# Cross-attention block on one core: running sums of the last head group put ahead of a low-part subtraction on VectorE

## The chip, the core and the metric

One core of a Trainium2 chip runs the whole kernel as one launch. The metric is device time in microseconds (us) of that launch, the median of several runs. The engines are named as the profile names them: PE is TensorE (PEld its weight loads), DVE is VectorE, ACT is ScalarE, POOL is GpSimd, SP is SyncE, whose queue issues nearly all the DMAs here.

## The reference

A transformer block with an attention whose scores are decayed with distance, for 16 batches of 256 rows with 512 features, 16 heads of 32 features, and a hidden layer of 2048:

```
q = x @ Wk.T + bk ; k = ctx @ Wk.T + bk ; v = ctx @ Wv.T + bv      # per head
scores  = q k^T / sqrt(32), masked to the lower triangle
s1      = softmax(scores) ; distcum = cumsum(s1) ; disttotal = sum(s1)
dist    = sqrt(clip((disttotal - distcum) * |i - j|, 0))
effect  = clip(exp(-softplus(gamma) * dist), 1e-5, 1e5)
attn    = softmax(scores * effect, masked)
x1      = layer_norm(x + (attn v) @ Wo.T + bo)
out     = layer_norm(x1 + relu(x1 @ W1.T + b1) @ W2.T + b2)
```

All data are float32. The large products are made on PE as three products of split operands, where an operand is a high part in the fp32r format and a low part, the rest.

## The kernel before, in words

Each engine has its own program, written out by hand in order; the engines meet only at semaphores. There is no scheduler: an instruction whose semaphore is late holds up all that stands behind it on its engine. The work is a software pipeline over batches. `over_batches` runs `first()`, then `step(i, ...)` for i = 2 to 15, then `final()` and one last `step`. A step of number i holds the attention of batch i, the last half of the attention of batch i - 1, the layers behind it, and the feed-forward of batches i - 2 and i - 1. The flag `now` says that batch i exists, `ahead` that batch i + 1 does too, so both are true in steps 2 to 14 and only `now` in step 15.

The attention of a batch goes in four head groups c = 0 to 3. For each of them DVE masks the scores (`mask_scores`, L1298), ACT exponentiates (`first_exp`, L890), DVE makes the running sums and scales them with distance (`running_sums`: the scan L1310, two reciprocals L1315 and L1316, `gz` L1318, eight products L1322), ACT forms the decay (`effect`), DVE multiplies it in (`decayed_scores`, L1328 and L1332), ACT exponentiates again (L910), and PE transposes and multiplies with v. DVE and ACT close a group with `concat` (L1357), `concat_high` (L933) and `concat_low` (L1361).

The feed-forward goes in eight pieces p of 256 hidden features. PE makes `hidden(b, p)` into one bank, ACT applies relu (L978) and rounds to the high part `h_hi` (L988), DVE subtracts to get the low part `h_lo` (`hidden_low`, L1405), and PE multiplies both into the two y banks (`add_hidden`, the groups of L227 to L229 that read `h_hi` and `h_lo`). ACT's relu of piece p + 1 waits until DVE has read the piece before it (`h_lo_ok`), since `h_sb` has one buffer.

At the end of a step PE has in order: `hidden(i - 1, 0)`, `attend(i, 1)`, `queries_keys(i + 1, 0)`, `hidden(i - 1, 1)`, `values(i + 1, 0)` where batch i + 1 has its values made in the step, and `add_hidden(i - 1, 0)`. The values of batches 2 to 5 (`AHEAD`) were made earlier, so steps 2, 3 and 4 have no `values(i + 1, 0)` there, and steps 5 to 14 do. `add_hidden(i - 1, 0)` waits for `h_lo` of that piece. In the same stretch POOL adds the bias of the output projection to the residual rows (`add_bias`, L1715: `u_sb` and `bo_bc` from SBUF) as soon as SP's DMA of these rows has landed.

ACT's order there is `first_exp(i, 3)`, relu and rounding of piece 0, `reciprocals(i, 1)`, half of the second exponentials, `qk_copy`, the other half, relu and rounding of piece 1, `concat_high(i, 1)`, and in steps 5 to 14 the copy of v.

Of the kernel before, what the change touches and what calls it, by code (L numbers as in the profile page):

```python
# [20 lines left out]
def build(nc, x_rows, x_t, ctx_t, wk, bk, wv, bv, wo, bo, gammas, ln1_w, ln1_b,  # L21
# [41 lines left out]
    with ExitStack() as whole:  # L63
# [1181 lines left out]
        def _(dve):  # L1245
# [47 lines left out]
            def mask_scores(i, c, g):  # L1293
                n = NS * c + g
                dve.wait_ge(s_mm, NS * NQ * i + n + 1)
                at = 0
                for b in S_GROUPS[g]:
                    m = nc.vector.tensor_tensor_reduce(  # L1298
                        out=s_sb[:, c % 2, W_AT[b] + 1:W_AT[b] + 1 + WIDTH[b]], in0=s_bank[n % 2][:, at:at + WIDTH[b]],
                        in1=mask[:, 0:WIDTH[b]], scale=1.0, scalar=NEG, op0=ALU.add, op1=ALU.max,  # L1300
                        accum_out=m1[:, c, b:b + 1])
                    at += WIDTH[b]
                m.then_inc(s_ok, 1)
                if g == NS - 1:
                    dve.wait_ge(s_ok, NS * (NQ * i + c + 1))
                    nc.vector.tensor_scalar(nm1[:, c], m1[:, c], -SCALE, None, ALU.mult).then_inc(nm1_ok, 1)  # L1306

            def running_sums(i, c):
                dve.wait_ge(e1_ok, NQ * i + c + 1)
                nc.vector.tensor_tensor_scan(w_sb[:, c % 2], carry[:], w_sb[:, c % 2], 0.0,  # L1310
                                             ALU.mult, ALU.add).then_inc(scan_ok, 1)
                dve.wait_ge(scan_ok, NQ * i + c + 1)

                top = WIDTH[NB // 2]
                nc.vector.reciprocal(zi[:, c, 0:NB // 2], w_sb[:, c % 2, top:QW:PAIR + R])  # L1315
                nc.vector.reciprocal(zi[:, c, NB // 2:NB], w_sb[:, c % 2, PAIR - 1:QW:PAIR]).then_inc(zi_ok, 1)  # L1316
                dve.wait_ge(zi_ok, NQ * i + c + 1)
                nc.vector.tensor_scalar(gz[:, c], zi[:, c], gamma2[:, c:c + 1], None, ALU.mult).then_inc(gz_ok, 1)  # L1318
                dve.wait_ge(gz_ok, NQ * i + c + 1)
                for b in ORDER:  # L1320
                    w = w_sb[:, c % 2, W_AT[b]:W_AT[b] + WIDTH[b]]
                    r = nc.vector.scalar_tensor_tensor(w, w, gz[:, c, SLOT[b]:SLOT[b] + 1], dist[:, 0:WIDTH[b]],  # L1322
                                                       ALU.mult, ALU.mult)
                r.then_inc(r_ok, 1)
# [14 lines left out]
            def totals(i, c):  # L1339
                dve.wait_ge(p_ok, 16 * i + HQ * c + HQ)  # L1340
                nc.vector.reciprocal(z2[:, c], z2[:, c]).then_inc(zi2_ok, 1)
                dve.wait_ge(zi2_ok, 3 * (NQ * i + c) + 1)
                nc.vector.tensor_copy(zi_pair[:, 0], z2[:, c]).then_inc(zi2_ok, 1)
                dve.wait_ge(zi2_ok, 3 * (NQ * i + c) + 2)
                nc.vector.tensor_tensor(zi_pair[:, 1], z2[:, c], zi_pair[:, 0].bitcast(F32),
                                        ALU.subtract).then_inc(zi2_ok, 1)
                dve.wait_ge(zi2_ok, 3 * (NQ * i + c) + 3)
                if c > 0 or i > 0:
                    dve.wait_ge(av_mm, NQ * i + c)
                parts = zi_pair[:].bitcast(F32).rearrange("p n b -> p (n b)")  # L1350
                nc.vector.tensor_tensor(zi_wide[:].rearrange("p n b r -> p (n b) r"),
                                        parts.unsqueeze(2).broadcast_to([P, 2 * NB, R]),
                                        delta[:].unsqueeze(1).broadcast_to([P, 2 * NB, R]), ALU.mult).then_inc(wide_ok, 1)
# [49 lines left out]
            def hidden_low(i, p):  # L1403
                dve.wait_ge(h_hi_ok, NP * i + p + 1)
                nc.vector.tensor_tensor(h_lo[:, p % 2], h_sb[:], h_hi[:, p % 2].bitcast(F32),  # L1405
                                        ALU.subtract).then_inc(h_lo_ok, 1)

            def add_rows(i):
                dve.wait_ge(y_step, NP * i + NP)
                for t in range(RT):  # L1410
                    nc.vector.tensor_tensor(rows[:, i % 2, t], y_bank[t][:], rows[:, i % 2, t], ALU.add).then_inc(y_ok, 1)

            def moments2(i):
                for t in range(RT):
                    dve.wait_ge(y_ok, RT * i + t + 1)
                    nc.vector.bn_stats(bn2[:, t], rows[:, i % 2, t]).then_inc(bn2_ok, 1)
                for t in range(RT):
                    dve.wait_ge(bn2_ok, RT * i + t + 1)
                    nc.vector.bn_aggr(mv2[:, t], bn2[:, t]).then_inc(mv2_ok, 1)
# [93 lines left out]
            def step(i, now, last, ffn, done, ahead):  # L1513

                if last:
                    totals(i - 1, 2)
                if ffn:
                    hidden_low(i - 2, 1)
                if now:
                    mask_scores(i, 0, 0)  # L1520
                    mask_scores(i, 0, 1)
                if last:
                    decayed_scores(i - 1, 3)
                if now:
                    mask_scores(i, 0, 2)
                if ffn:
                    hidden_low(i - 2, 2)
                if done:
                    moments2(i - 3)
                if now:  # L1530
                    running_sums(i, 0)
                if last:
                    concat(i - 1, 2)
                if ffn:
                    hidden_low(i - 2, 3)
                if last:
                    concat_low(i - 1, 2)


                if last:  # L1540
                    totals(i - 1, 3)
                if done:
                    finish_rows(i - 3)
                if now:
                    mask_scores(i, 1, 0)
                    mask_scores(i, 1, 1)
                    decayed_scores(i, 0)
                if ffn:
                    hidden_low(i - 2, 4)
                if now:  # L1550
                    mask_scores(i, 1, 2)
                if last:
                    concat(i - 1, 3)
                    concat_low(i - 1, 3)
                if now:
                    running_sums(i, 1)
                if ffn:
                    hidden_low(i - 2, 5)


                if now:
                    totals(i, 0)
                    mask_scores(i, 2, 0)
                if last:
                    residual(i - 1, 0)
                if now:
                    mask_scores(i, 2, 1)
                    decayed_scores(i, 1)
                if ffn:
                    hidden_low(i - 2, 6)  # L1570
                if last:
                    residual(i - 1, 1)
                    moments1(i - 1)
                if now:
                    mask_scores(i, 2, 2)
                if last:
                    weigh1(i - 1)
                    shift1(i - 1)
                if now:
                    running_sums(i, 2)  # L1580
                    concat(i, 0)
                if ffn:
                    hidden_low(i - 2, 7)


                if now:
                    totals(i, 1)
                    mask_scores(i, 3, 0)
                    mask_scores(i, 3, 1)
                if last:  # L1590
                    rows_low(i - 1, 0)
                if now:
                    concat_low(i, 0)
                if last:
                    rows_low(i - 1, 1)
                if now:
                    decayed_scores(i, 2)
                    mask_scores(i, 3, 2)
                if ahead:
                    inputs_low(i + 1)  # L1600
                if ffn and i <= B:
                    add_rows(i - 2)
                if last:
                    hidden_low(i - 1, 0)
                if now:
                    running_sums(i, 3)
                if now and not ahead:
                    hidden_low(i - 1, 1)
                if now:
                    concat(i, 1)  # L1610
                    concat_low(i, 1)
# [179 lines left out]
```

## Time and profile before

| | |
|---|---|
| median of 3 runs | 1521.49 us (1520.37 to 1522.3) |
| profiled execution | 1522.3 us, span 1520.5 us |
| PE matmul busy | 1463.5 us, 96% of the span |
| PEld weight load busy | 1224.5 us, 81% |
| DVE busy | 1179.5 us, 78% |
| ACT busy | 1020.9 us, 67% |
| POOL busy | 114.0 us, 7% |
| DMA | 337.27 MB, 222 GB/s on average |

The span is that of the profiled execution, from its first to its last instruction; the execution itself is 1.8 us longer. Busy shares are means over a start-up of some 160 us, in which PE waits often, a steady part, and an end of some 100 us. A start time in a row is counted from the start of the span.

### The profile page before, as it was taken

The numbers are of one execution on the slowest core, as the hardware profiler recorded it, in microseconds if no ns is written. First come the engines' busy times: TensorE is split into PE (matmuls) and PEld (weight loads), VectorE is DVE, ScalarE is ACT, GpSimd is POOL, SyncE is SP. The second block draws the span as 40 slices with busy tenths as digits, with TensorE's granted clock in tenths as the row PEclk, the third lists the DMA queues.
The fourth block names the chain that finished last, engine by engine and source line by source line (L and its number), as shares of the span: only waits on it lengthen the run. The fifth ranks groups of instructions, "written<-read, shape, count | busy, mean of one in ns | idle before, by whom it ended". The sixth has DMA issues, their size and how long they took to land.

```text
span 1520.5 us, 34669 instructions
## 1 busy us (share of the span) xinstructions
PE 1463.5 (96%) x13024; PEld 1224.5 (81%) x13024; DVE 1179.5 (78%) x3972; ACT 1020.9 (67%) x2664; POOL 114.0 (7%) x101
## 2 busy tenths in 40 slices
PE   5788899999999999999999999999999999999997
PEld 4456788888888888888888888888888888888886
DVE  6997869887887869688787978878787786968533
ACT  4765767777686766767677767667677676776622
POOL 4113001010000001001010100001010000100000
PEclk9898899999999999999999999999999999999999
DMA  7665657666566556555565655556655556655876
GB/s 278 253 246 194 222 195 261 225 222 235 199 260 223 209 208 210 207 209 209 209 234 195 219 211 209 209 198 230 212 221 194 208 209 208 219 200 194 314 263 253
DMA packets 64998, 337.27 MB, mean 222 GB/s; under 512 B 8384, under 2 KB 9408, under 8 KB 32192
## 3 DMA queue, kind: packets, MB, share of 16 engines
q1 hardware_dynamic: 64256, 335.06, 61.2%
q8 instruction: 104, 1.70, 0.5%
q14 instruction: 62, 0.51, 0.1%
q10 hardware_dynamic: 576, 0.00, 0.0%
HBM read 307.77 MB, written 27.26 MB: 220 GB/s over the span
## 4 chain that ended last, share of the span: by engine, by line
PE 74%; DVE 18%; ACT 3%; DMA 2%; issue 1%; SPq 0%; ACTq 0%; DVEq 0%
PE bank L227 21%; PE bank L229 19%; PE bank L228 19%; PE bank L487 8%; PE bank L501 5%; DVE w_sb L1322 4%; DVE w_sb L1310 4%; PE bank L526 2%; DVE s_sb L1298 2%; DVE w_sb L1332 1%; DVE w_ring L1290 1%; DVE rows L1392 1%; DMA w_ring<-w_split 1%; ACT w_sb L890 1%; PE bank L516 1%
## 5 line engine op out<-in xcount | busy, mean ns | idle before, releaser
L227 PE MATMUL bank<-xt_hi,w_ring 128*128 128x256 f32 x1024 | 299.8, 293 | 3.6 <-DMA w_ring<-w_split 1.8
L229 PE MATMUL bank<-xt_hi,w_ring 128*128 128x256 f32 x1024 | 291.5, 285 | 0.0
L228 PE MATMUL bank<-xt_lo,w_ring 128*128 128x256 f32 x1024 | 291.2, 284 | 0.0
L1298 DVE CUSTOM_DVE_ANT_0 s_sb<-bank,mask 128x256 f32<-128x256 f32 (+7 forms) x512 | 129.5, 304 | 117.2 <-PE bank L487 116.1
L890 ACT ACTIVATE w_sb<-s_sb,nm 128x161 f32<-128x161 f32 (+7 forms) x512 | 164.2, 404 | 79.6 <-DVE nm L1306 79.6
L920 ACT COPY pt_sb<-bank 128x512 f32<-128x512 f32 x192 | 111.6, 581 | 153.1 <-PE bank L501 153.1
L227 PE MATMUL bank<-w_ring,h_hi 128*128 128x512 f32 x512 | 206.7, 404 | 2.0 <-DVE h_lo L1405 1.6
L910 ACT ACTIVATE p_sb<-w_sb,nm 128x32 f32<-128x32 f32 (+7 forms) x512 | 205.7, 405 | 3.0 <-DVE nm L1337 2.9
L227 PEld LDWEIGHTS bank<-xt_hi,w_ring 128*128 128x128 f32 x1024 | 197.5, 193 | 11.4 <-issue 10.8
L229 PE MATMUL bank<-w_ring,h_lo 128*128 128x512 f32 x512 | 200.2, 391 | 0.0
L228 PE MATMUL bank<-w_ring,h_hi 128*128 128x512 f32 x512 | 200.1, 391 | 0.0
L228 PEld LDWEIGHTS bank<-xt_lo,w_ring 128*128 128x128 f32 x1024 | 198.0, 193 | 0.3
L229 PEld LDWEIGHTS bank<-xt_hi,w_ring 128*128 128x128 f32 x1024 | 197.6, 193 | 0.0
L487 PE MATMUL bank<-qk_sb 32*32 32x256 f32 (+7 forms) x4096 | 165.0, 288 | 23.4 <-DVE m L1298 21.0
L1310 DVE TENSOR_TENSOR_SCAN w_sb<-carry,w_sb 128x1160 f32<-128x1160 f32 x64 | 171.7, 2683 | 13.3 <-ACT w_sb L890 13.3
L487 PEld LDWEIGHTS bank<-qk_sb 32*32 32x32 f32 x4096 | 102.2, 105 | 93.7 <-issue 39.4
L1322 DVE SCALAR_TENSOR_TENSOR w_sb<-w_sb,gz,dist 128x160 f32<-128x160 f32 (+7 forms) x512 | 173.8, 412 | 2.3
L978 ACT ACTIVATE h_sb<-bank,b_col 128x256 f32<-128x256 f32 x256 | 106.0, 465 | 76.8 <-PE bank L229 76.7
L1405 DVE TENSOR_TENSOR h_lo<-h_sb,h_hi 128x512 fp32r<-128x512 f32 x128 | 102.1, 798 | 54.2 <-ACT h_hi L988 54.2
L1332 DVE CUSTOM_DVE_ANT_0 w_sb<-w_sb,s_sb 128x160 f32<-128x160 f32 (+7 forms) x512 | 127.8, 316 | 2.2
L501 PE MATMUL bank<-ident,p_sb 128*128 128x128 f32 x768 | 119.1, 278 | 3.9 <-ACT pt_sb L920 3.9
L227 PEld LDWEIGHTS bank<-w_ring,h_hi 128*128 128x128 f32 x512 | 96.2, 188 | 28.7 <-issue 6.8
(134 smaller groups left out, 2940.8 us busy)
## 6 DMA issues: line engine op xcount, KB each, us to landing
w_ring<-w_split SPq DMA_DIRECT2D x252, 1024.0 KB, 4.9
w_split<-w_ring SPq DMA_DIRECT2D x32, 512.0 KB, 4.9
x_raw<-x_t SPq DMA_DIRECT2D x16, 512.0 KB, 3.9
c_raw<-ctx_t SPq DMA_DIRECT2D x16, 512.0 KB, 5.0
u_sb<-x_rows SPq DMA_DIRECT2D x16, 512.0 KB, 6.2
ring_raw<-w SPq DMA_DIRECT2D x32, 256.0 KB, 5.1
out<-rows SPq DMA_DIRECT2D x15, 512.0 KB, 7.1
ahead_c<-ctx_t SPq DMA_DIRECT2D x4, 512.0 KB, 9.4
```

The lines of the kernel that those rows point to most:

```text
L227: nc.tensor.matmul(dst, a_hi, b_hi, start=start, stop=False)
L228: nc.tensor.matmul(dst, a_hi, b_lo, start=False, stop=False)
L229: return nc.tensor.matmul(dst, a_lo, b_hi, start=False, stop=stop)
L487: mm = nc.tensor.matmul(s_bank[n % 2][on, at:at + WIDTH[b]], qk_sb[on, c % 2, 0, R * b:R * b + R], qk_sb[on, c % 2, 1, S - WIDTH[b]:S], st ...
L501: mm = nc.tensor.transpose(pt_bank[:, P * m:P * m + P], p_sb[:, at:at + P], ident[:])
L890: e = nc.scalar.activation(w_sb[:, c % 2, at], s_sb[:, c % 2, at], ACT.Exp, scale=SCALE, bias=nm1[:, c, b:b + 1])
L910: e = nc.scalar.activation(p_sb[:, at:at + WIDTH[b]], w_sb[:, c % 2, W_AT[b]:W_AT[b] + WIDTH[b]], ACT.Exp, scale=SCALE, bias=nm2[:, c, b:b ...
L920: nc.scalar.copy(pt_sb[:, n], pt_bank[:]).then_inc(pt_ok, 1)
L1298: m = nc.vector.tensor_tensor_reduce(out=s_sb[:, c % 2, W_AT[b] + 1:W_AT[b] + 1 + WIDTH[b]], in0=s_bank[n % 2][:, at:at + WIDTH[b]], in1=m ...
L1310: nc.vector.tensor_tensor_scan(w_sb[:, c % 2], carry[:], w_sb[:, c % 2], 0.0, ALU.mult, ALU.add).then_inc(scan_ok, 1)
L1322: r = nc.vector.scalar_tensor_tensor(w, w, gz[:, c, SLOT[b]:SLOT[b] + 1], dist[:, 0:WIDTH[b]], ALU.mult, ALU.mult)
L1332: r = nc.vector.tensor_tensor_reduce(out=w, in0=w, in1=s_sb[:, c % 2, W_AT[b] + 1:W_AT[b] + 1 + WIDTH[b]], scale=1.0, scalar=NEG, op0=ALU. ...
```

## The change

In DVE's program of a step the running sums of head group 3 now stand ahead of the low part of hidden piece 0, in the steps that have both `now` and `ahead` (2 to 14). In step 15 and behind it the order stays. No instruction is added or taken away, no tile or wait changes, and the programs of PE, ACT, POOL and SP are the same.

```diff
@@ DVE, def step(i, now, last, ffn, done, ahead)
                 if ffn and i <= B:
                     add_rows(i - 2)
+                if now and ahead:
+                    running_sums(i, 3)
                 if last:
                     hidden_low(i - 1, 0)
-                if now:
+                if now and not ahead:
                     running_sums(i, 3)
-                if now and not ahead:
                     hidden_low(i - 1, 1)
                 if now:
                     concat(i, 1)
```

On DVE, at the end of step 2, these rows stood in a row (`h_lo` is the low part of hidden piece 0, `e1_ok` says that ACT's first exponentials of group 3 are done, `h_hi_ok` that the high part is):

```order
L1411 TENSOR_TENSOR rows<-bank7,rows 128x512
L1405 TENSOR_TENSOR h_lo<-h_sb,h_hi 128x512 [waits h_hi_ok]
L1310 SCALAR_TENSOR_TENSOR w_sb<-carry,w_sb 128x1160 [waits e1_ok]
L1315 RECIPROCAL zi<-w_sb 128x4 [waits scan_ok]
L1316 RECIPROCAL zi<-w_sb 128x4
L1318 TENSOR_SCALAR gz<-zi,gamma2 128x8 [waits zi_ok]
L1322 SCALAR_TENSOR_TENSOR w_sb<-w_sb,gz,dist 128x160 [waits gz_ok]
```

The scan used to start behind the subtraction. Now the same place on DVE reads:

```order
L1411 TENSOR_TENSOR rows<-bank7,rows 128x512
L1310 SCALAR_TENSOR_TENSOR w_sb<-carry,w_sb 128x1160 [waits e1_ok]
L1315 RECIPROCAL zi<-w_sb 128x4 [waits scan_ok]
L1316 RECIPROCAL zi<-w_sb 128x4
L1318 TENSOR_SCALAR gz<-zi,gamma2 128x8 [waits zi_ok]
L1322 SCALAR_TENSOR_TENSOR w_sb<-w_sb,gz,dist 128x160 [waits gz_ok]
```

The subtraction has left its place between the sums of the rows (L1411) and the scan. It comes back behind the last of the eight products, still on DVE in the changed kernel:

```order
L1322 SCALAR_TENSOR_TENSOR w_sb<-w_sb,gz,dist 128x64
L1322 SCALAR_TENSOR_TENSOR w_sb<-w_sb,gz,dist 128x256
L1322 SCALAR_TENSOR_TENSOR w_sb<-w_sb,gz,dist 128x32
L1405 TENSOR_TENSOR h_lo<-h_sb,h_hi 128x512 [waits h_hi_ok]
L1357 TENSOR_TENSOR cc_sb<-bank3,cc_sb 128x256 [waits zi_row_ok]
L1361 SCALAR_TENSOR_TENSOR cc_lo<-cc_sb,bv_col,cc_hi 128x256 [waits cc_hi_ok]
```

It now has the twelve instructions of the running sums in front of it, and what follows it is what followed them.

## Rows read from the trace of the kernel before

**Rows 1.** One step: length, busy PE, PEld, DVE, ACT, POOL; clock, DMA, GB/s.
```profile
680.00:770.00 90.00, 90.00 (x818) 76.07 (x817) 71.28 (x247) 63.26 (x167) 6.88 (x3) 1.00 0.58 211
```
**Rows 2.** Waits between 270 and 1350 us: total us, times, longest.
```profile
DVE h_lo L1405 <- ACT h_hi L988: 6.5, 12, 0.5
...
PE bank L501 <- ACT pt_sb L920: 0.6, 1, 0.6
```
**Rows 3.** Timeline of DVE, end of step 7 and on: start, duration, instruction.
```profile
686.47 1.28 DVE L1411 TENSOR_TENSOR rows<-bank,rows 128x512 f32<-128x512 f32 x2
688.30 0.69 DVE L1405 TENSOR_TENSOR h_lo<-h_sb,h_hi 128x512 fp32r<-128x512 f32 x1 [0.55 <-ACT h_hi L988]
688.91 2.57 DVE L1310 TENSOR_TENSOR_SCAN w_sb<-carry,w_sb 128x1160 f32<-128x1160 f32 x1
...
691.79 1.92 DVE L1318 TENSOR_SCALAR gz<-zi,gamma 128x8 f32<-128x8 f32 x1
695.99 0.41 DVE L1357 TENSOR_TENSOR cc_sb<-bank,cc_sb 128x256 f32<-128x256 f32 x1
...
713.18 0.23 DVE L1318 TENSOR_SCALAR gz<-zi,gamma 128x8 f32<-128x8 f32 x1
```
**Rows 4.** Timeline of ACT, the same stretch.
```profile
684.33 2.57 ACT L890 ACTIVATE w_sb<-s_sb,nm 128x161 f32<-128x161 f32 x8 [2.03 <-DVE nm L1306]
...
692.21 0.81 ACT L978 ACTIVATE h_sb<-bank,b_col 128x256 f32<-128x256 f32 x2
```
**Rows 5.** Timeline of PE, first matmul of add_hidden(i - 1, 0), steps 2 and 7.
```profile
256.16 0.40 PE L227 MATMUL bank<-w_ring,h_hi 128*128 128x512 f32 x1
...
694.13 0.39 PE L227 MATMUL bank<-w_ring,h_hi 128*128 128x512 f32 x1
```
**Rows 6.** Timeline of POOL, the bias of steps 2, 7 and 11.
```profile
252.44 2.40 POOL L1715 TENSOR_TENSOR u_sb<-u_sb,bo_bc 128x1024 f32<-128x1024 f32 x1 [14.23 <-DMA u_sb<-x_rows]
...
688.92 4.77 POOL L1715 TENSOR_TENSOR u_sb<-u_sb,bo_bc 128x1024 f32<-128x1024 f32 x1 [15.59 <-DMA u_sb<-x_rows]
...
1048.93 2.77 POOL L1715 TENSOR_TENSOR u_sb<-u_sb,bo_bc 128x1024 f32<-128x1024 f32 x1 [15.49 <-DMA u_sb<-x_rows]
```
**Rows 7.** Timeline of DVE beside that bias, step 11.
```profile
1049.35 4.79 DVE L1310 TENSOR_TENSOR_SCAN w_sb<-carry,w_sb 128x1160 f32<-128x1160 f32 x1
```
**Rows 8.** Timeline of DVE, step 15, the low part of hidden piece 1.
```profile
1416.63 0.68 DVE L1405 TENSOR_TENSOR h_lo<-h_sb,h_hi 128x512 fp32r<-128x512 f32 x1
```
**Rows 9.** Timeline of PE from step 15 on; in brackets its idle time.
```profile
1417.37 0.50 PE L227 MATMUL bank<-w_ring,h_hi 128*128 128x512 f32 x1 [1.56 <-DVE h_lo L1405]
...
1474.07 0.36 PE L227 MATMUL bank<-xt_hi,w_ring 128*128 128x256 f32 x1 [1.84 <-DMA w_ring<-w_split]
1474.27 0.28 PE L228 MATMUL bank<-xt_lo,w_ring 128*128 128x256 f32 x1
1474.38 0.28 PE L229 MATMUL bank<-xt_hi,w_ring 128*128 128x256 f32 x1
...
1475.77 0.41 PE L228 MATMUL bank<-xt_lo,w_ring 128*128 128x256 f32 x1
1475.98 0.41 PE L229 MATMUL bank<-xt_hi,w_ring 128*128 128x256 f32 x1
```
**Rows 10.** Waits between 100 and 165 us.
```profile
PE bank L487 <- DVE m L1298: 11.0, 3, 4.9
```
**Rows 11.** Ten us of PE from each restart: length, busy, granted clock, DMA.
```profile
105.60:115.60 10.00, 10.00 (x67) 0.83 0.79 279
124.20:134.20 10.00, 10.00 (x45) 0.71 0.57 192
158.90:168.90 10.00, 9.40 (x76) 0.74 0.97 350
1474.00:1484.00 10.00, 9.93 (x59) 0.83 0.83 321
1417.40:1427.40 10.00, 9.48 (x56) 1.00 0.81 303
```

## The prediction

> **What bounds the kernel now.** I read the busy time by stage first. In a step of the steady part PE is busy for all of 90 us, while DVE has 19 us and ACT 27 us to spare [rows 1]. The waits say the same: between 270 and 1350 us the only entry in which PE's matmuls wait for another engine is 0.6 us, once [rows 2]. So PE sets the pace from step 2 to step 14. Whatever lets DVE finish sooner is worth nothing there, and whatever makes PE wait is paid in full, since PE has no idle time later in which to catch up. The question is therefore when PE needs `h_lo` of piece 0, and when DVE will now have it.
>
> **What the change removes.** DVE stands idle for 0.55 us ahead of `h_lo`, waiting for ACT's `h_hi` [rows 3]; that wait occurs 12 times for 6.5 us in all in the stretch of rows 2. The running sums need only ACT's first exponentials, done at 684.33 + 2.57 = 686.90, before DVE ends its row sums at 686.47 + 1.28 = 687.75 [rows 3, 4]. So in the new order the scan starts at once, at about 687.67 (a following instruction starts some 0.08 us before the listed end of the one ahead, as 688.91 against 688.30 + 0.69 shows), and the 0.55 us of idling go. Since PE, not DVE, sets the pace, I take this as 0.
>
> **What it moves.** `h_lo` now waits for the whole of the running sums, and two things wait for `h_lo`: `add_hidden(i - 1, 0)` on PE, and ACT's relu of piece 1. In step 7 PE starts `add_hidden` at 694.13, which is 5.83 us behind the old start of `h_lo`; in step 2, which has no `values(i + 1, 0)`, it starts at 256.16, some 3 us behind that start [rows 5].
>
> How long do the running sums take? In step 7 from 688.91 to the start of what follows, 695.99: 7.08 us [rows 3]. Only 5.4 us of it is DVE's own work (7.08 less the excess of `gz`, 1.92 us where an undisturbed one takes 0.23 [rows 3], that is 1.69). The excess is POOL's bias. It arrives in the same stretch and shuts DVE out, or is shut out, whichever comes second:
> - Scan first (step 7): POOL starts at 688.92, is listed with 4.77 us instead of 2.40 and ends at 693.69; `gz` ends at 691.79 + 1.92 = 693.71 [rows 3, 6].
> - POOL first (step 11): POOL ends at 1048.93 + 2.77 = 1051.70, and the scan, 4.79 us instead of 2.57, ends at 1054.14, 2.44 us behind it [rows 6, 7].
>
> The old order already pays this stall, but inside 8 us in which nobody needs DVE. In the new order it lies ahead of `h_lo`. The Trainium skill, "SBUF — State Buffer", section "Who interferes with whom", has this as a rule: a DVE instruction with two SBUF inputs and a GpSimd one that reads SBUF exclude each other for a whole instruction, and issue order decides who blocks. The trace agrees (2.44 us above), and by that rule the scan, with its two SBUF inputs, is blocked in the new order as it was in step 11 of the old one.
>
> **When h_lo is ready.** PE starts 0.06 us behind the end of `h_lo`: 1416.63 + 0.68 = 1417.31, then 1417.37 [rows 8, 9]. Two cases follow.
> - Scan first: 7.08 of running sums + 0.69 of `h_lo` + 0.06 = 7.83 us behind the start of the scan. Step 7: 687.67 + 7.83 = 695.50 against 694.13, so PE starts 1.37 us late.
> - POOL first: from POOL's end 2.44 + 2.82 (the rest of the running sums, 5.4 less a scan of 2.57) + 0.69 + 0.06 = 6.01 us. Step 2: POOL starts at 252.44 and ends at 254.84, so PE can start at 260.85 instead of 256.16: 4.69 us late [rows 5, 6].
>
> I worked the other steps in the same way from their own rows; they repeat these patterns. Steps 2, 3, 4 give 4.69, 4.16 and 4.48, together 13.3 us. Steps 6, 8, 10, 14 (POOL first) give 1.67 to 1.88, together 7.0. Steps 5, 7, 9, 11, 12, 13 (scan first) give 1.36 to 1.41, together 8.3. The sum is **28.6 us**. Step 15 already has such a wait, 1.56 us [rows 9], and it stays.
>
> **What lies on top.** A matmul group started cold costs a little: the first one after the wait in step 15 is listed with 0.50 instead of 0.40 us [rows 5, 9]. 13 x 0.11 = 1.4 us.
>
> The clock is the larger item. After the wait of 1.84 us at 1474 the granted clock was 0.83 over the next 10 us, that is 3.4 us at the lower level (1.2 of 2.4 GHz); after the 1.56 us of step 15 it stayed at 1.00 [rows 9, 11]. The three waits of 3.0 to 4.9 us in the start-up (11.0 us together [rows 10]) were followed by 0.83, 0.71 and 0.74: 3.4, 5.8 and 5.2 us, mean 4.8 [rows 11]. In such a stretch matmuls come 0.21 us apart instead of 0.11 to 0.12 [rows 9], so 0.43 to 0.48 of its length is lost; I take 0.45. For the three long waits of steps 2 to 4 that is 3 x 4.8 x 0.45 = 6.5 us. The ten short waits show as 0.2 us less of idle time, since the last matmul drains (in step 15 PE lost 1.75 us for 1.56 listed), so 1.2 to 1.7 us: below the 1.84 after which the clock fell, six of them below the 1.56 after which it did not. I take no fall for them. Both ends: none anywhere gives 0, one behind each of the 13 gives 6.5 + 10 x 3.4 x 0.45 = 21.8 us. By the formula of the Trainium skill, "TensorE: Matmul & The Clock Gate", section "HAM oscillation", a throttled stretch costs half of its length, which would make the three 7.2 us instead of 6.5.
>
> **What waits beside PE.** ACT's relu of piece 1 started at 692.21 [rows 4] and would now start behind `h_lo`, at about 695.4. ACT then waited for DVE's `concat` at 695.99 anyway, so its queue (rounding, `concat_high`, the copy of v) runs about 0.5 us later than before in step 7 and some 1 us later in the steps with POOL first. Behind it stands the copy of transposes that come from PE, which is itself 1.4 us late: hidden, 0. In steps 2 to 4 ACT's delay is about 5 us against PE's 4.2 to 4.7, with the same cover. If this cover is gone, up to 0.5 us a step is added, 6 us, which I keep for the upper end.
>
> **The sum.** 28.6 + 1.4 + 6.5 = 36.5 us. The profiled execution took 1522.3 us with a span of 1520.5; the change adds to the span, so 1522.3 + 36.5 = 1558.8 for that execution, which lies 0.8 us above the median of the runs. Against the median: 1521.5 + 36.5 = **1558 us**, 2.4% slower.
>
> **The rivals.**
> 1. *The waits come, the clock does not fall.* The long waits follow a long stretch of full load, not a start-up with several gaps. Then 30.0 us: 1551.5. Against it: the wait of 1.84 us at 1474 also followed full load, and the clock fell.
> 2. *The clock falls behind the short waits too.* Four of them are nearly as long as the one at 1474. With all ten: 1521.5 + 30.0 + 21.8 = 1573; with the four, 1564.
> 3. *POOL's bias no longer lies in the way* (its DMA lands later or earlier in relation to DVE in the new rhythm). Then `h_lo` is ready 5.4 + 0.69 + 0.06 = 6.15 us behind the start of the scan, in step 7 at 693.8, before PE needs it. Only steps 2 to 4 wait, 2.5 us each, 7.5 in all, and with a short fall of the clock behind some of them about 10: 1531. Against it: the DMA is issued behind the same PE work as DVE's row sums, so both shift together; POOL's start lay in a window from 0.4 us before to 1.4 us behind the end of the row sums in all 13 steps.
> 4. *Faster.* If DVE's queue set the pace at the end of a step (its concat, next mask and decay are what PE waits for), the 0.55 us saved would come through in each of 13 steps: 7.1 us, 1514.3. It decides only if PE reaches `add_hidden` later than 6.7 us behind the old start of `h_lo`; the trace has 5.83 in step 7 and less in step 2 [rows 3, 5].
> 5. *No difference.* The order changes, but PE's wait is made good elsewhere. That needs idle time on PE, of which rows 1 and 2 show none.
>
> **How the numbers follow.** Forecast 0.48, rival 1 0.18, rival 2 0.18, rival 3 0.09, rival 5 0.03, rival 4 0.04. The likeliest case has 1553 to 1564 by itself (0.4 us a step in POOL's arrival is 5 us). The range takes in rivals 1 and 2: 1544 to 1573; rivals 3, 4 and 5 are left out, 0.16. About 0.2% (3 us) can be told from no change; that makes faster 0.03, same 0.03, slower 0.94.
>
> **What would show it.** Right: in the changed trace PE's first matmul that reads `h_hi` at the end of steps 2 to 14 is released by `h_lo` (L1405), with 4 to 4.5 us of idle time in three steps and 1.2 to 1.7 us in ten; the waits list has 13 such entries with 26 us; the granted clock drops behind the first three; DVE's idle time in front of L1405 is gone; the 90 us steps become about 91.5 us long. Wrong: PE without a wait there in steps 5 to 14 (POOL's bias elsewhere, rival 3); low clock in the middle of the span (rival 2); or PE idle time released by other lines (L501, L487), which would mean that the delay on ACT is not covered.

## The result, and the profile after

The changed kernel takes 1555.38 us (median of 4 runs, 1555.12 to 1556.75) against 1521.89 us before: ratio 1.0223, 95% interval 1.0205 to 1.0241. It is 33.5 us slower. The forecast was 1558 with a range of 1544 to 1573. The profiled execution has a span of 1556.7 us, 36.2 us more than the 1520.5 before.

The page of the changed kernel: its first lines, the shares of the chain that ended last, and one of its groups (line, instruction, busy us, mean ns, idle time just ahead and what ended it):

```profile
span 1556.7 us, 34669 instructions
...
PE 1470.5 (94%) x13024; PEld 1226.4 (79%) x13024; DVE 1179.4 (76%) x3972; ACT 1021.6 (66%) x2664; POOL 122.8 (8%) x101
...
PE 60%; DVE 30%; ACT 5%; DMA 2%; issue 2%; POOL 0%; SPq 0%; POOLq 0%; ACTq 0%; DVEq 0%
...
L227 PE MATMUL bank<-w_ring,h_hi 128*128 128x512 f32 x512 | 211.3, 413 | 28.5 <-DVE h_lo L1405 27.9
```

The number of instructions is the same, and DVE and ACT are as busy as before. What is new is in the last row: PE's first group that reads `h_hi` has 28.5 us of idle time ahead of it, 27.9 of it ended by `h_lo`. In the chain that ended last DVE has 30%; it had 18%.

The waits of the changed kernel between 270 and 1390 us (total us, times, longest):

```profile
ACT h_sb L978 <- DVE h_lo L1405: 40.3, 12, 3.6
...
PE bank L227 <- DVE h_lo L1405: 21.7, 12, 4.4
...
ACT cc_hi L933 <- DVE cc_sb L1357: 10.1, 24, 0.5
```

The first two are new. The third is a wait that shrank; in the kernel before, between 270 and 1350 us, it was

```profile
ACT cc_hi L933 <- DVE cc_sb L1357: 43.6, 36, 3.3
```

so most of what ACT now waits for `h_lo` it used to wait for `concat`, a little further on in its queue. The 12 waits of DVE for `h_hi` [rows 2] have gone, as the forecast had it, and PE has 12 waits in their place (the thirteenth, of step 2, lies ahead of this stretch).

Step 7, the answer to [rows 3 to 6]: DVE, POOL, ACT and PE in their timelines.

```profile
709.46 1.28 DVE L1411 TENSOR_TENSOR rows<-bank,rows 128x512 f32<-128x512 f32 x2
710.66 4.57 DVE L1310 TENSOR_TENSOR_SCAN w_sb<-carry,w_sb 128x1160 f32<-128x1160 f32 x1
...
718.05 0.68 DVE L1405 TENSOR_TENSOR h_lo<-h_sb,h_hi 128x512 fp32r<-128x512 f32 x1
```
```profile
710.39 2.40 POOL L1716 TENSOR_TENSOR u_sb<-u_sb,bo_bc 128x1024 f32<-128x1024 f32 x1 [14.07 <-DMA u_sb<-x_rows]
```
```profile
718.83 0.84 ACT L978 ACTIVATE h_sb<-bank,b_col 128x256 f32<-128x256 f32 x2 [3.52 <-DVE h_lo L1405]
...
720.23 0.51 ACT L933 ACTIVATE cc_hi<-cc_sb,bv_col 128x256 fp32r<-128x256 f32 x1
```
```profile
718.79 0.50 PE L227 MATMUL bank<-w_ring,h_hi 128*128 128x512 f32 x1 [1.51 <-DVE h_lo L1405]
```

The scan starts 0.08 us before the listed end of the row sums (710.74), with no idle time. POOL had come first here (710.39), so the scan is listed with 4.57 us and ends at 715.23, 2.44 us behind POOL's end at 712.79. `h_lo` ends at 718.73, and PE starts 0.06 us later. PE had waited 1.51 us.

What stands behind these waits is in the ten us that follow each of them (length, PE busy with its count, granted clock, DMA share, GB/s); the rows of steps 2, 3, 4, 5 and 6:

```profile
260.18:270.18 10.00, 10.00 (x72) 0.75 0.28 107
351.34:361.34 10.00, 10.00 (x66) 0.70 0.31 112
443.26:453.26 10.00, 10.00 (x65) 0.69 0.27 105
534.96:544.96 10.00, 10.00 (x91) 1.00 0.48 165
626.86:636.86 10.00, 10.00 (x91) 1.00 0.46 152
```

In steps 2 to 4 the clock is at 0.75, 0.70 and 0.69: 5.0, 6.0 and 6.2 us of the ten at the lower level, mean 5.7. PE gets 65 to 72 matmuls done in that time instead of 91. In the ten steps from 5 on it stays at 1.00.

Where the time went is plainest in the length of a step, taken from the start of one `queries_keys(i, 0)` on PE to the next. A length holds the wait of one step. Means, in us:

| kernel | the three with the waits of steps 2 to 4 | the nine with those of steps 5 to 13 |
|---|---|---|
| before | 85.00 | 90.11 |
| changed | 91.74 | 91.73 |
| new order in steps 2 to 4 alone | 91.12 | 90.10 |
| new order in steps 5 to 14 alone | 85.09 | 91.71 |
| changed, bias late | 88.77 | 90.12 |
| changed, with filler | 88.86 | 91.74 |
| changed, filler and bias late | 87.41 | 90.12 |
| old order, bias late | 85.11 | 90.14 |
| scan alone ahead of `h_lo` | 86.33 | 90.13 |
| the same in steps 5 to 14 alone | 85.08 | 90.14 |

Changed less before: 3 x 6.74 = 20.2 us and 10 x 1.62 = 16.2 us (step 14 taken like the nine), together 36.4, where the spans differ by 36.2.

The three long steps can be cut in three stages by the start times of PE's matmuls: from `queries_keys(i + 1, 0)` to the first matmul of `add_hidden(i - 1, 0)`, from there to the next group that reads `h_hi`, and the rest. Means of the three, in us:

| kernel | up to `add_hidden` | up to the next group | the rest |
|---|---|---|---|
| before | 5.76 | 8.34 | 70.91 |
| changed | 10.18 | 11.03 | 70.53 |
| changed, bias late | 8.23 | 10.02 | 70.52 |
| changed, with filler | 9.91 | 8.42 | 70.53 |
| changed, filler and bias late | 8.56 | 8.29 | 70.56 |
| new order in steps 2 to 4 alone | 10.19 | 10.45 | 70.49 |
| scan alone ahead of `h_lo` | 7.41 | 8.43 | 70.49 |

The first column holds the wait, and the second what the low clock and the restart cost behind it. In the third column 0.38 us a step come back in the changed kernel.

### The profile page after: what moved, and what is told of

The parts are those of the page before. It is cut to its first block, busy times and chain, and to the rows that moved or that the text cites. A ratio compares the mean times of both kernels' runs of the same rounds, so it can differ in the third digit from the quotient of the medians.

```text
span 1556.7 us, 34669 instructions
## 1 busy us (share of the span) xinstructions
PE 1470.5 (94%) x13024; PEld 1226.4 (79%) x13024; DVE 1179.4 (76%) x3972; ACT 1021.6 (66%) x2664; POOL 122.8 (8%) x101
## 4 chain that ended last, share of the span: by engine, by line
PE 60%; DVE 30%; ACT 5%; DMA 2%; issue 2%; POOL 0%; SPq 0%; POOLq 0%; ACTq 0%; DVEq 0%
PE bank L227 17%; PE bank L229 15%; PE bank L228 15%; PE bank L487 7%; DVE w_sb L1322 7%; DVE w_sb L1310 6%; PE bank L501 4%; DVE w_sb L1332 2%; DVE s_sb L1298 2%; DVE gz L1318 1%; DVE rows L1392 1%; PE bank L526 1%; ACT w_sb L899 1%; ACT w_sb L897 1%; DVE c_lo L1258 1%
## 5 line engine op out<-in xcount | busy, mean ns | idle before, releaser
L227 PE MATMUL bank<-w_ring,h_hi 128*128 128x512 f32 x512 | 211.3, 413 | 28.5 <-DVE h_lo L1405 27.9
L920 ACT COPY pt_sb<-bank 128x512 f32<-128x512 f32 x192 | 111.6, 581 | 179.1 <-PE bank L501 179.1
L228 PE MATMUL bank<-w_ring,h_hi 128*128 128x512 f32 x512 | 203.0, 397 | 0.0
L1310 DVE TENSOR_TENSOR_SCAN w_sb<-carry,w_sb 128x1160 f32<-128x1160 f32 x64 | 178.6, 2790 | 13.1 <-ACT w_sb L890 13.1
L1405 DVE TENSOR_TENSOR h_lo<-h_sb,h_hi 128x512 fp32r<-128x512 f32 x128 | 87.5, 684 | 47.2 <-ACT h_hi L988 47.2
```

The costliest lines, as they stand in the source:

```text
L227: nc.tensor.matmul(dst, a_hi, b_hi, start=start, stop=False)
L228: nc.tensor.matmul(dst, a_hi, b_lo, start=False, stop=False)
L920: nc.scalar.copy(pt_sb[:, n], pt_bank[:]).then_inc(pt_ok, 1)
```

## The experiments

All are compared with the kernel before on the same chip, whose medians there were 1521.3 to 1522.1 us.

**1. POOL's bias later.**

```diff
 # POOL, step(i)
                 if last and now:
+                    pool.wait_ge(h_lo_ok, NP * (i - 1) + 1)
                     add_bias(i)
```

> The changed kernel, but POOL's bias addition (L1716) waits until h_lo of hidden piece 0 has been written, so POOL and DVE no longer meet between the row sums and h_lo. Theory (POOL's stall of some 1.7 to 2.4 us is part of the delay of h_lo): h_lo is ready about 6.15 us behind the start of the scan; steps 5 to 14 have no PE wait at add_hidden(i - 1, 0), steps 2 to 4 keep about 2.3 us of idle time each. Some 1528 to 1534 us, against 1555.4 for the changed kernel. Rival (the length of the running sums alone does it): the ten waits of 1.2 to 1.6 us stay and only some us are won, above 1545.

Measured: 1531.42 us, ratio 1.0069 (1.0054 to 1.0084). In step 6 of this kernel, DVE and POOL:

```profile
610.10 2.56 DVE L1310 TENSOR_TENSOR_SCAN w_sb<-carry,w_sb 128x1160 f32<-128x1160 f32 x1
...
615.49 0.68 DVE L1405 TENSOR_TENSOR h_lo<-h_sb,h_hi 128x512 fp32r<-128x512 f32 x1
```
```profile
616.25 2.40 POOL L1716 TENSOR_TENSOR u_sb<-u_sb,bo_bc 128x1024 f32<-128x1024 f32 x1 [20.27 <-DVE h_lo L1405]
```

The scan takes 2.56 us, and `h_lo` ends 6.07 us behind its start. The steps from 5 on are as long as in the kernel before (90.12), and PE has no wait there. The rival falls: the running sums alone would have met the deadline of the ten steps; the 1.7 to 2.1 us of POOL's exclusion (from the start of the scan to the end of `h_lo` it is 7.7 to 8.2 us in the changed kernel) made them miss it. Steps 2 to 4 still wait 2.3 us each, and behind each of the three the clock was at 0.83 for ten us:

```profile
259.92:269.92 10.00, 10.00 (x84) 0.83 0.53 190
348.70:358.70 10.00, 10.00 (x84) 0.83 0.54 189
437.44:447.44 10.00, 10.00 (x84) 0.83 0.52 186
```

**2 and 3. The new order in part of the steps.** The condition of the moved call, once as

```diff
-                if now and ahead:
+                if now and ahead and i + 1 in AHEAD:
                     running_sums(i, 3)
```

and once with `not in AHEAD`; the other steps keep the old order.

> The new order in steps 2, 3 and 4 alone, the old one in all others. Theory: three PE waits of 4.0 to 4.4 us of idle time and three stretches at the lower clock, 19 to 21 us over the kernel before: 1541 to 1543. Rival (the ten short waits carry most of the loss, or the long ones are made good later): under 1535.

Measured: 1539.74 us, ratio 1.0126 (1.0109 to 1.0144), 17.7 us over the kernel before. A little under the 19 to 21 of the forecast; in the profiled execution the lengths add 18.4. PE waits 4.33, 3.95 and 4.48 us, as in the changed kernel, but the clock came back sooner on the mean, behind the second and third of them (the first stretch was longer):

```profile
259.67:269.67 10.00, 10.00 (x67) 0.72 0.30 105
351.04:361.04 10.00, 10.00 (x85) 0.85 0.36 119
441.69:451.69 10.00, 10.00 (x76) 0.77 0.28 105
```

That is 5.6, 3.0 and 4.6 us at the lower level, mean 4.4 instead of the 5.7 of the changed kernel. These lengths are shorter by 0.62 us (91.12 against 91.74), and 0.58 of it lies in the stage behind `add_hidden`: 0.45 us for each us less at the lower level. How long the clock stays low behind one and the same wait thus differs from run to run; what decides it is not tested.

> The new order in steps 5 to 14 alone. Theory: ten PE waits of 1.2 to 1.6 us, no fall of the clock, 14 to 17 us over the kernel before: 1536 to 1539; together with the run that changes steps 2 to 4 alone it adds up to the whole loss of 33.5 to 36. Rival (the clock falls behind short waits as well): 1545 or more, and low clock in the middle of the span. Rival (short waits are absorbed): under 1526.

Measured: 1538.32 us, ratio 1.0113 (1.0098 to 1.0128), 16.3 us over the kernel before, ten waits of 1.18 to 1.57 us, and the clock at 1.00 from 250 us to 1400. The two parts add up: 17.7 + 16.3 = 34.0 against 33.5 for the whole. So neither part is absorbed by the other, and no cost hangs on the change as a whole. Step 15, which has the old order, had a wait of 2.24 us for `h_lo` in this run, and the clock stayed at 1.00 behind it.

**4. Work in place of waiting.** Twelve matmuls on PE ahead of `add_hidden(i - 1, 0)` in steps 2 to 4, whose result nobody reads:

```diff
 # PE, step(i), behind hidden(i - 1, 1)
+                if ahead and i + 1 in AHEAD:
+                    pe.wait_ge(qk_ok, NQ * i + 5)
+                    for k in range(KT):
+                        three_passes(pj_bank[:], c_hi[:, k, 0:P], c_lo[:, k, 0:P], wv_hi[:, k], wv_lo[:, k],
+                                     k == 0, k == KT - 1)
                 if last:
                     add_hidden(i - 1, 0)
```

> The changed kernel with 12 matmuls more on PE in steps 2, 3 and 4, just ahead of add_hidden(i - 1, 0), into the free projection bank; nobody reads their result (the output stays the same). They fill about 2.8 us of the 4.2 to 4.7 us in which PE waits, and leave 1.2 to 1.7 us of idle time. Theory (part of the loss is the clock that falls behind the long waits): h_lo comes when it did, the clock no longer falls there, and the kernel gets 5 to 7 us FASTER than the changed one though it does more: 1549 to 1551. Rival (the wait itself is the whole cost): no difference, 1555.

Measured: 1548.96 us, ratio 1.0184 (1.0169 to 1.0199), 6.4 us faster than the changed kernel with 36 matmuls more. The ten us behind the waits of steps 2, 3 and 4, and the first of them on PE:

```profile
260.67:270.67 10.00, 10.00 (x91) 1.00 0.45 157
349.50:359.50 10.00, 10.00 (x91) 1.00 0.48 158
438.33:448.33 10.00, 10.00 (x91) 1.00 0.45 152
```
```profile
260.67 0.50 PE L227 MATMUL bank<-w_ring,h_hi 128*128 128x512 f32 x1 [1.18 <-DVE h_lo L1410]
```

The idle time is 1.18 us instead of 4.42, and the clock stays. The rival falls: waiting was not the whole cost.

The lengths differ by 91.74 - 88.86 = 2.88 us a step, but not all of this is the clock. `h_lo` came 0.27 us earlier on the mean (first column of the stages), since POOL's bias came second in all three steps here and first in steps 2 and 4 of the changed kernel. The rest is the clock by itself: 11.03 - 8.42 = 2.60 us a step, over a mean of 5.7 us at the lower level, so 0.46 of such a stretch was lost. By these profiled executions the filler saves 8.6 us, by the medians 6.4: the changed kernel's profiled execution lay 3.1 us above its median. How much the low clock costs in its other executions is therefore not shown.

**5. The same with the old order, a control.** The bias waits as in experiment 1, in the kernel before.

> The kernel before (old order) with POOL's bias waiting for h_lo of hidden piece 0, the control for the run that does the same in the new order. Theory: POOL's stall costs nothing in the old order, since nobody waits for DVE there; no difference, 1520 to 1524. Rival (taking POOL off DVE is a gain of its own, which would explain part of the 24 us won in the new order): 1518 or less.

Measured: 1522.21 us, ratio 1.0002 (0.9992 to 1.0011). The exclusion itself has not gone in this run. The bias now starts behind `h_lo` and meets the scan and `gz`, as in step 7:

```profile
691.14 4.61 POOL L1715 TENSOR_TENSOR u_sb<-u_sb,bo_bc 128x1024 f32<-128x1024 f32 x1 [15.75 <-DVE h_lo L1405]
```
```profile
693.85 1.92 DVE L1318 TENSOR_SCALAR gz<-zi,gamma 128x8 f32<-128x8 f32 x1
```

So the control shows that to make the bias late wins nothing by itself in the old order, not what a kernel without any exclusion would take. That the exclusion costs nothing there follows from PE, which between steps 2 and 14 of the kernel before waits 0.8 us in all. It became a cost when it came to lie ahead of a result that PE waits for.

**6 and 7. Half of the move.** In `running_sums`, directly behind the scan, with (i - 1, 0) handed in for head group 3 (the changed calls are left out here):

```diff
+                if between is not None:
+                    hidden_low(*between)
                 dve.wait_ge(scan_ok, NQ * i + c + 1)
```

Once in steps 2 to 14, once in 5 to 14 alone.

> Half of the move, in steps 2 to 14: the scan stands ahead of h_lo, the rest of the running sums behind it. Theory (a deadline: PE needs h_lo 6.5 us behind the end of the row sums in steps 5 to 14, 3.5 us behind it in steps 2 to 4): h_lo is ready 5.0 to 5.5 us behind; no wait in steps 5 to 14, a wait of 1.6 to 2.0 us in steps 2 to 4, with a fall of the clock behind some of them: 1527 to 1532. Rival (the loss goes with how much is put ahead of h_lo): a scan of 2.57 of 5.4 us gives about half of the loss, 1538.

Measured: 1525.21 us, ratio 1.0020 (1.0011 to 1.0030), 3.4 us over the kernel before. No wait in steps 5 to 14; 1.47, 1.55 and 1.44 us in steps 2 to 4, with the clock at 1.00 behind all three:

```profile
258.28:268.28 10.00, 10.00 (x91) 1.00 0.71 249
344.70:354.70 10.00, 10.00 (x91) 1.00 0.67 243
430.90:440.90 10.00, 10.00 (x91) 1.00 0.69 246
```

It is under my 1527 to 1532: I had the clock fall behind some of them, and the waits come out shorter than 1.6 us. The rival (the loss goes with the share moved) falls by a wide margin, since half of the work moved costs a tenth of the loss. It is a deadline, not a proportion.

> The scan ahead of h_lo in steps 5 to 14 alone, the old order elsewhere. DVE's idle time of 0.55 us in front of h_lo goes in ten steps, and no deadline is missed. Theory (PE sets the pace): no difference, 1520 to 1524, no PE wait for h_lo between steps 5 and 14. Rival (DVE's time at the end of a step counts): 5 us faster, 1516.

Measured: 1522.24 us, ratio 1.0000 (0.9991 to 1.0010). Ten times 0.55 us of idle time gone from DVE, and nothing gained. PE sets the pace.

**8. Step 15, the opposite move.** In the kernel before, for step 15 alone:

```diff
-                if now:
-                    running_sums(i, 3)
                 if now and not ahead:
                     hidden_low(i - 1, 1)
+                if now:
+                    running_sums(i, 3)
```

> The kernel before with one exchange in step 15 alone, the other way round: h_lo of hidden piece 1 stands ahead of running_sums(15, 3), where the kernel before has it behind and PE waits 1.56 us for it. Theory (the same deadline, met by the opposite move): the PE wait at add_hidden(14, 1) is gone, the scan ends some 0.7 us later than before, hidden behind PE; 1 to 2 us faster, about 1520.3, at the edge of what can be measured, but plain in the waits of the trace. Rival (the running sums of the last head group of the last batch are what the end of the kernel hangs on): the wait moves to another line and the time stays or grows.

Measured: 1522.6 us, ratio 1.0012 (1.0003 to 1.0021): not faster. My theory fails here, and what the rival had foreseen came: the wait moved to another line, and the time grew a little if anything. PE, ACT and DVE of this kernel:

```profile
1421.50 0.63 PE L501 MATMUL bank<-ident,p_sb 128*128 128x128 f32 x4 [2.32 <-ACT pt_sb L920]
```
```profile
1418.98 0.51 ACT L933 ACTIVATE cc_hi<-cc_sb,bv_col 128x256 fp32r<-128x256 f32 x1 [3.94 <-DVE cc_sb L1357]
...
1420.77 0.58 ACT L920 COPY pt_sb<-bank 128x512 f32<-128x512 f32 x1
```
```profile
1411.60 1.62 DVE L1405 TENSOR_TENSOR h_lo<-h_sb,h_hi 128x512 fp32r<-128x512 f32 x1 [3.41 <-ACT h_hi L988]
1413.15 2.56 DVE L1310 TENSOR_TENSOR_SCAN w_sb<-carry,w_sb 128x1160 f32<-128x1160 f32 x1
...
1418.53 0.42 DVE L1357 TENSOR_TENSOR cc_sb<-bank,cc_sb 128x256 f32<-128x256 f32 x1
```

The wait of 1.56 us for `h_lo` [rows 9] has gone, and one of 2.32 us has come at the next group of transposes, where the kernel before has none (its own wait of 0.52 us is one group of transposes later, and that one has gone). The reader sees the chain from bottom to top: `h_lo` must wait for ACT and then for POOL, the running sums move back, `concat` (L1357) with them, ACT's `concat_high` (L933) waits for `concat`, and the copy of the transposes (L920), which PE needs next, stands behind it in ACT's queue. Counted from the same matmul ahead of all this (L516, at 1405.28 before and 1405.77 here), PE reaches these transposes at 15.73 instead of 14.99 us, 0.74 late.

What the exchange won on one edge it lost on the other, and the clock took more. Ten us from the new wait on:

```profile
1421.50:1431.50 10.00, 10.00 (x69) 9.00 (x70) 5.30 (x24) 8.78 (x23) 0.00 (x0) 0.83 0.55 198
```

Behind the 1.56 us of the kernel before the clock had stayed at 1.00 [rows 11]. With it low for 3.4 us PE is 1.54 us late at the next matmul of L516 (23.74 instead of 22.20), and stays so. The medians of this experiment differ by 1.3 us.

**9. Both repairs at once.** Filler and late bias in the changed kernel.

> The changed kernel with the 12 matmuls more on PE in steps 2, 3 and 4 (their result is not used) and with POOL's bias behind h_lo. Theory (delay of h_lo, POOL's stall and clock are all there is): PE needs h_lo 6.3 us behind the end of the row sums in every step and has it at 6.15; waits under 0.3 us, some 8.4 us more of matmuls in place of waiting: 1529 to 1532 (the time of the kernel before and 3 x 2.8 us of added work). Rival (something else in the new order costs too, on ACT or in the queues behind it): over 1535.

Measured: 1527.5 us, ratio 1.0036 (1.0023 to 1.0049), 5.7 us over the kernel before, a little under the forecast. PE has no wait of 0.2 us or more between 200 and 1400 us. The lengths with steps 2 to 4 are 87.41, 2.41 over the kernel before, for some 2.75 us of added matmuls (PE reaches `add_hidden` 2.80 us later and wins 0.35 back in the rest of the step). So nothing else in the new order costs anything that shows. Of the three causes (late `h_lo`, POOL, clock) none is left over.

No kernel of the study beats the kernel before.

## Why the prediction was right, and where its terms were off

**What bounds the kernel.** Right, but for the 1.1 us that came back (below). Rows 1 and 2 said that PE has no slack. The run that takes 0.55 us of idle time from DVE in ten steps has ratio 1.0000, and the two partial kernels add up to the whole.

**The 0.55 us removed, taken as 0.** Right, by the same run.

**The delay of h_lo.** Right in its parts: scan at once, PE 0.06 us behind `h_lo`, 2.44 us from POOL's end to the scan's in the POOL-first case. The idle times were forecast as 4 to 4.5 us in three steps and 1.2 to 1.7 in ten; the trace has 4.42, 3.96, 4.43 and 1.18 to 1.60. Which of the two engines comes first was not the same in each step: in step 7 POOL came 1.2 us behind the row sums before and 0.35 us ahead of their end now, which made its wait 1.51 instead of 1.2 us. It is in the bounds given for POOL's arrival. One sentence of the forecast was too broad: that the old order pays the stall in a stretch in which nobody needs DVE. Where POOL came first, the instruction held up there was `h_lo` itself, as in step 2 of the kernel before:

```profile
253.17 2.22 DVE L1405 TENSOR_TENSOR h_lo<-h_sb,h_hi 128x512 fp32r<-128x512 f32 x1 [0.54 <-ACT h_hi L988]
```

It ended 0.77 us before PE needed it at 256.16 [rows 5]. The old order met this deadline too, but by less than a microsecond.

**The size of the three long steps.** The net cost of the wait was mis-sized. The sum had 13.3 us for steps 2 to 4 and 0.11 us a step for the restart. By the stages of the result section PE reached `add_hidden` 10.18 - 5.76 = 4.42 us late on the mean, 13.3 in all, as forecast, and the restart cost 0.09 (8.42 - 8.34, with filler). But 0.38 us a step come back in the rest of the step, so 12.4 us were left. What came back is a wait that I did not put into the account: in the kernel before PE waits for ACT's copy of the transposes in these steps (0.6 us once in rows 2, and 0.22 us in the step before). With PE later, those waits are gone in the changed trace. So rival 5, "made good elsewhere", was true to the extent of about 1 us. The half move shows the same: 1.49 us of mean idle time, 1.65 us late at `add_hidden`, and lengths only 1.33 us longer.

**The clock.** The mechanism was right and the size too small. The forecast took 4.8 us at the lower level behind each of the three long waits and a loss of 0.45, 6.5 us. The loss was right: 0.46 with filler against without, 0.47 in the kernel with the late bias. The stretches were longer, 5.7 us on the mean, so 3 x 2.60 = 7.8 us. I had taken the mean of three start-up waits with other work behind them. The Trainium skill, "TensorE: Matmul & The Clock Gate", section "HAM oscillation", puts the loss at half; the runs here lie a little below it. No fall behind the ten short waits: right, in all ten. The wait of 1.84 us that served as the upper mark was a weak one, though, as the last section shows.

**The ten short steps.** Forecast 15.3 + 1.1 = 16.4 us; the lengths give 16.2.

**The sum.** 12.4 + 7.8 + 16.2 = 36.4, forecast 36.5. That it meets so closely is partly luck, since two terms were off by 1.2 and 1.3 us in opposite directions. The lower end of the range, 1544, comes from no sum of the forecast. The medians moved by 33.5 us, not by 36: the profiled execution of the changed kernel took 1558.5 us, 3 us more than the median of its runs, while that of the kernel before lay 0.4 us above its median of 1521.89. Why it took longer is not known; the clock's part differs between executions (experiment 2), and so the 7.8 us hold for this execution alone.

**What waits beside PE, taken as 0.** Right for steps 2 to 14. In step 7 `concat_high` starts 9.49 us behind the end of the row sums instead of 8.69, 0.8 us later, and the run with both repairs leaves nothing over. Experiment 8 shows that such cover is local: in step 15 the same queue of ACT came 0.8 us later, and PE 0.74.

**The rivals.** Rival 1 (no fall of the clock) falls by experiment 4, rival 2 by the clock of the ten steps. Rival 3 was not what the change did, but experiment 1 made it happen, at 1531.4 where the prediction had worked out 1531. Rival 4 falls by experiment 7.

## What to carry to other kernels

Before work is put ahead of a result that another engine needs, read two times from the trace: when the consumer reaches its wait, and when the producer is done with everything that will now stand in front, the stalls by a third engine included. As long as the second comes first the move costs nothing, and beyond it nearly every us is paid on an engine that has no idle time; filling a producer's idle time is worth nothing if that engine is not the bound. Behind a wait of a few us on PE look at the granted clock as well: here it was 39% of the loss in the profiled steps with long waits (2.60 of 6.74 us).

## What the runs showed of the hardware that I had not expected

The clock fell behind all three waits of 2.3 us in the kernel with the late bias (3.4 us of the next ten at the lower level, about 1.6 us lost each: 10.02 - 8.34 of the stages, less 0.09 for the restart) and behind those of 4.0 to 4.4 us in the changed kernel (5.0 to 6.2 us at the lower level, 2.6 us lost). It fell behind none of 36 waits of 1.18 to 1.60 us: 10 in the changed kernel, 10 in the one with the new order in steps 5 to 14, 13 with filler and 3 with the half move. A kernel with more matmuls was therefore 6.4 us faster than one that waited instead.

Between these lengths the wait alone does not tell. Behind 1400 us the eleven kernels have 15 waits of PE of 1.72 to 2.24 us, in step 15 and close to the end. Behind six of them the clock was at 0.83 over the next ten us, behind nine at 1.00; the longest, 2.24 us, is among the nine, and one of 1.80 us among the six. What decides between them is open.

POOL's bias, whose start depends on a DMA, arrived anywhere from 0.4 us ahead of to 1.5 us behind the end of DVE's row sums in steps 2 to 14, wherever its program was not changed, with a different pattern from step to step in each kernel. Which of the two engines is then listed with the longer duration changes with it, in the listed duration of the scan (2.56 or 4.57 us), of `gz` (0.23 or 1.92) or of POOL (2.40 to 4.77); the delay of what stands behind them changes by 0.5 us at most (7.7 to 8.2 us from the start of the scan to the end of `h_lo` in the changed kernel).
